# The expert stage at the end of a graph network kernel: experts in pairs, with the gate weights multiplied in ahead of the last products

## The chip, the cores and the metric

The kernel runs on one core of a Trainium2 chip. The metric is the device time of one execution in microseconds (us); lower is better. TensorE is called PE below, VectorE DVE, ScalarE ACT, GpSimd POOL; SP starts the large transfers.

## The reference

2500 nodes of 256 features pass through four layers, each added to its input: a relational graph layer over 80000 edges, a gated dense layer, two graph convolutions with batch norm, and a layer of experts. Only the last one is changed. With x the layer-normed rows (2500 x 256):

```
shared = relu(relu(x @ sW1 + sb1) @ sW2 + sb2) @ sW3 + sb3          # 256 -> 256 -> 128 -> 256
expert_e = relu(relu(x @ eW1[e] + eb1[e]) @ eW2[e] + eb2[e]) @ eW3[e] + eb3[e]   # 256 -> 128 -> 64 -> 256, 4 experts
gates = softmax(x @ gW + gb)
topv, topi = top_k(gates, 2)
w = softmax(topv)
out = x_before + shared + sum of w * expert over the two chosen experts
```

All is float32. The kernel computes all four experts for every node and gives the two that are not chosen the weight 0.

## The kernel before

The rows X stay in SBUF as 20 tiles of 125 nodes (`TP`), four tiles to a group of 500 (`TG`, `GN`), five groups (`G`). The order on each engine is written out by hand, with a semaphore for each kind of step; the loops over groups are hardware loops with the last group written out behind them. PSUM has eight banks, and each step names the bank it uses.

The last graph convolution ends, on PE, with the products of lines 1547 to 1555, one tile after another into banks 4 to 7, and on DVE with the rows of lines 939 to 944, which take the positive part and add it to X. The layer norm in front of the experts is `layernorm(g, 3)` on DVE (`ln_stats`: four statistics, their aggregates and the variance; then POOL's power, line 433; then `ln_apply`: four scalings into `nrm`), `ln_transposes` on PE (eight transposes into banks 0 and 1) and `ln_copy` on ACT, into `pT3`, the group turned so that features lie on partitions. For group 0 it comes after the last row of the graph layer (line 971).

Then comes `second_ffn`, once per group on each of three engines.
- PE (lines 1562 to 1600): gate logits, for each tile two products with 4 moving columns and one with a row of ones that adds the bias; six first products (two halves of the shared layer, four experts), each of 500 columns and two steps over the features, in banks 5 and 6 by turns; the transposes of the next group; the second products, one of the shared layer and one of 64 outputs for each expert, again in banks 5 and 6; then for each tile the shared layer's last product and four experts' last products. These five results lie apart in three banks, and there are two such sets (`M3`), so the third tile waits until the first has been read.
- ACT (lines 1222 to 1240): evicts each first and second product with bias and positive part, and does the two exponentials of the gates, the first behind the six evictions, the second behind the copies of the next group.
- DVE (lines 974 to 1018): first the layer norm of the next group, the shared bias `add_rows`, then the chain of small steps for the gates (softmax, the choice of two, the weights), each linked to the one before by a semaphore, and for each tile five linked steps: add the shared result, then add each expert's result times its weight.

Each expert's last bias is a 65th row of `eW3`, against a row of ones in `e2`, which POOL writes (line 516). SP loads the weights of the stage when the last statistics of the graph layer are done (lines 378 to 389), and stores a group when all its tiles are complete (line 393).

## Time and profile before

| | us |
|---|---|
| median of 3 runs | 1766.44 (1766.13 to 1771.22) |
| the profiled execution | 1766.23 |
| its span, first to last instruction | 1764.5 |
| PE busy | 1425.6 |
| DVE busy | 838.0 |
| ACT busy | 423.4 |
| POOL busy | 649.8 |
| mean granted PE clock | 0.945 |

The first 1576 us are the graph layers and the dense layer. Busy time of PE is modelled from the starts of its instructions, so it is near the length of any stretch in which PE issues without pause. A float32 product appears as two weight loads and two matmuls. A granted clock of 1.00 is 2.4 GHz, 0.50 is 1.2 GHz.

### The profile page before, as it was taken

To read this page: it belongs to the slowest core of one execution; us is meant where nothing else is said; L and a number is where in the kernel's file an instruction comes from. 1 tells how busy PE (TensorE), PEld (TensorE's weight loads), DVE (VectorE), ACT (ScalarE), POOL (GpSimd) and SP (SyncE) were. 2 spreads that over 40 slices of the span, in tenths; PEclk is the share of its full clock that TensorE was granted. 3 is DMA by queue.
4 is the path that set the end of the run, shared out by engine and by line. 5 is a ranking of instruction groups with operands and counts; after the bars stand their busy time and mean duration, and the time that the engine had idled before them with its cause. 6 is when DMAs were issued, how large, how long until landed. Compare 5 with 4: busy or idle time off the path is not lost.

```text
span 1764.5 us, 33810 instructions
## 1 busy us (share of the span) xinstructions
PE 1425.6 (81%) x5742; PEld 799.3 (45%) x5743; DVE 838.0 (47%) x2550; ACT 423.4 (24%) x1338; POOL 649.8 (37%) x695
## 2 busy tenths in 40 slices
PE   2766768888788787887887679895999799969997
PEld 1523334444445444454444436562444444455554
DVE  7355555565555455554545479715301500044444
ACT  3211222222222232222323131211001400132321
POOL 3377777777766565555545410000000000010000
PEclk7699999999999999999999899996999999988999
DMA  5344444444433343333323200000000000010000
GB/s 141 103 132 131 130 130 131 130 131 131 131 113 108 94 112 103 89 89 87 97 79 101 78 0 1 1 0 29 1 0 0 1 0 0 0 36 12 12 12 24
DMA packets 46231, 119.03 MB, mean 67 GB/s; under 512 B 12312, under 2 KB 25503, under 8 KB 46135
## 3 DMA queue, kind: packets, MB, share of 16 engines
q0 software_dynamic: 30480, 102.46, 21.0%
q1 hardware_dynamic: 15655, 15.65, 3.2%
q14 instruction: 79, 0.65, 0.1%
q8 instruction: 17, 0.28, 0.1%
HBM read 112.30 MB, written 5.76 MB: 67 GB/s over the span
## 4 chain that ended last, share of the span: by engine, by line
PE 43%; issue 23%; DVE 15%; POOL 7%; DMA 5%; DVEq 4%; ACT 2%; ACTq 2%; POOLq 0%; SPq 0%
PE bank L1367 9%; PE bank L1527 7%; POOL mid L450 6%; PE bank L1362 6%; PE bank L1392 5%; DMA mid<-h_table,slots 4%; PE bank L1576 3%; DVE rows L713 3%; PE bank L1456 2%; DVE rows L714 2%; DVE low L794 2%; DVE low L791 2%; PE bank L1446 2%; DVEq L727 1%; DVE X L1013 1%
## 5 line engine op out<-in xcount | busy, mean ns | idle before, releaser
L450 POOL DMA_INDIRECT mid<-h_table,slots x625 | 599.4, 959 | 344.2 <-ACT slots L1068 213.1
L1367 PE MATMUL bank<-mid,rows 128*100 x1552 | 481.9, 393 | 0.0
L1362 PE MATMUL bank<-rows,mid 128*128 128x500 bf16 x776 | 299.7, 386 | 203.8 <-DVE rows L713 114.7
L713 DVE TENSOR_SCALAR rows<-rows,low 128x500 bf16<-128x500 uint16 x776 | 290.4, 374 | 363.6 <-PE bank L1367 322.2
L1527 PE MATMUL bank<-adj,mid 125*128 (+1 forms) x1200 | 257.2, 376 | 10.4 <-DVE mid L874 9.8
L1362 PEld LDWEIGHTS bank<-rows,mid 128*128 x776 | 74.6, 96 | 421.4 <-issue 402.8
L1367 PEld LDWEIGHTS bank<-mid,rows 128*100 128x100 f32 x1552 | 222.5, 169 | 66.7 <-issue 14.3
L714 DVE SCALAR_TENSOR_TENSOR rows<-node_no,dst_of,low 128x100 f32 (+1 forms) x776 | 244.7, 315 | 0.0
L1068 ACT ACTIVATE slots<-src_of (+1 forms) x631 | 129.1, 205 | 387.8 <-PE bank L1367 310.4
L1527 PEld LDWEIGHTS bank<-adj,mid 125*128 (+1 forms) x1200 | 116.7, 97 | 150.4 <-DVE mid L874 10.1
L433 POOL TENSOR_TENSOR rstd<-veps,half 125x4 f32 (+1 forms) x20 | 20.2, 1010 | 349.0 <-DVE veps L549 349.0
L495 POOL TENSOR_TENSOR bn_rs<-bn_ve,half 128x2 f32<-128x2 f32 x3 | 2.1, 696 | 352.0 <-DVE bn_ve L847 352.0
L929 DVE COPY rows<-bank 128x500 f32<-128x500 f32 x8 | 5.1, 674 | 211.2 <-PE bank L1527 211.2
L1392 PE MATMUL bank<-rows,low 128*125 128x256 f32 x400 | 92.5, 387 | 2.5 <-ACT low L1110 2.5
L1392 PEld LDWEIGHTS bank<-rows,low 128*125 128x125 f32 x400 | 74.7, 190 | 18.3 <-issue 4.7
L1456 PE MATMUL bank<-mid,low 128*125 128x256 f32 x320 | 70.8, 382 | 2.5 <-ACT low L1152 2.5
L1110 ACT ACTIVATE low<-bank 128x200 f32<-128x200 f32 x100 | 34.1, 341 | 152.5 <-PE bank L1382 151.4
L1446 PE MATMUL bank<-rows,mid 128*128 (+1 forms) x160 | 68.3, 583 | 1.8 <-ACT low L1152 1.1
L1456 PEld LDWEIGHTS bank<-mid,low 128*125 128x125 f32 x320 | 60.2, 190 | 13.8 <-issue 3.3
L1093 ACT ACTIVATE adj<-bank 125x500 f32 (+1 forms) x100 | 60.9, 609 | 0.0
L1576 PE MATMUL bank<-adj 128*128 128x500 f32 x120 | 60.3, 665 | 0.0
L1191 ACT ACTIVATE rows<-bank 128x500 f32<-128x500 f32 x12 | 6.2, 587 | 217.1 <-PE bank L1527 217.1
(251 smaller groups left out, 1246.7 us busy)
## 6 DMA issues: line engine op xcount, KB each, us to landing
mid<-h_table,slots POOLq DMA_INDIRECT x625, 2.9
h_table<-adj SPq DMA_DIRECT2D x5, 560.0 KB
X<-in_x SPq DMA_DIRECT2D x5, 448.0 KB
out_dram<-X SPq DMA_DIRECT2D x5, 448.0 KB
mid<-in_L_ffn_w SPq DMA_DIRECT2D x2, 1024.0 KB
rows<-in_L_gnn_basis SPq DMA_DIRECT2D x1, 1024.0 KB
adj<-in_L_ffn_eW SPq DMA_DIRECT2D x1, 512.0 KB
h_table<-adj SPq DMA_DIRECT2D x5, 65.0 KB
```

Source lines behind the costliest of these rows:

```text
L450: pool.indirect_dma_start(ring[:, u, :], None, h_table, bass.IndirectOffsetOnAxis(slots[:, u:u + 1], 0)).then_inc(gathered[u], 16)
L713: nc.vector.tensor_scalar(hot_key[:, u, :], key_win[:, deep, :], key_of[:, c], None, ALU.is_equal).then_inc(key_hot, 1)
L714: nc.vector.scalar_tensor_tensor(out=hot_rel[:, u, :].rearrange("p (b n) -> p b n", b=NB), in0=node_no[:, bass.ds(g * GP, GP)].unsqueeze(1 ...
L1068: nc.scalar.activation(slots[:, bass.ds(v % RING, 1)], src_of[:, col], ACT.Copy).then_inc(slot_ok, 1)
L1093: nc.scalar.activation(AT[:, :, bass.ds(g * GP, GP)], bank[deep][0:TP, 0:KEYS].rearrange("p (s n) -> p s n", n=GP), ACT.Copy, accum_out=ov ...
L1362: mm(bank[deep][:, 0:KEYS], ring16[:, at, 2 * D:2 * ROW].rearrange("p a n -> p (a n)"), hot_key[:, u, :], start=new and u == 0, stop=True, ...
L1367: mm(bank[3 + deep][0:BW, 0:D], hot_rel[:, u, :], ring[:, at, 0:D].rearrange("p a n -> p (a n)"), start=new and u == 0, stop=True, skip_gr ...
L1392: mm(bank[7][0:TP, 0:D], sumT[:, k, b, :], basis[:, b, k, :], start=(b == 0 and k == 0), stop=False)
L1446: last = mm(bank[(m + 2) % 4][:, 0:GN], w1[:, k, m * P:(m + 1) * P], XT[:, k, bass.ds(g * GN, GN)], start=(k == 0), stop=(k == KD - 1))
L1456: last = mm(o, hT[:, m, j * TP:(j + 1) * TP], w2[:, m, :], start=(m == 0), stop=(m == HM - 1))
L1527: last = mm(bank[(5 * f + i) % 8][:, 0:GN], w, v, start=start and part == 0, stop=True, skip_group_check=True)
L1576: last = mm(bank[(5, 6)[m % 2]][:, 0:GN], w, pT3[:, k, :], start=(k == 0), stop=(k == KD - 1))
```

## The change

- Experts go in pairs: the 64 outputs of two experts lie one above the other in one bank, so `e2` has two parts of 128 rows and `eW3` two of 128 rows. The second products are one of the shared layer and two pairs.
- The gate weights are multiplied into `e2`: ACT writes each weight 64 times side by side (`w_rep`), PE turns that with the identity into banks 3 and 4 (`spread_w`), and DVE multiplies `e2` by the bank. The last products of a tile, one of the shared layer and two of the pairs, then sum in one region of PSUM, with four regions for the four tiles (`M3`), and DVE adds one result per tile to X.
- The experts' last biases are no longer a 65th row. DVE adds them from rows in SBUF, times the gate weight, four steps per tile, tile by tile in turns.
- The gate logits are computed turned (4 x 500), evicted by ACT with their bias, and turned back by four small products behind the second of the first products. ACT's exponentials come behind the third and fifth eviction.
- On DVE the layer norm of the next group is split: the statistics come behind the logits, the scalings behind the choice.
- The layer norm of group 0 comes ahead of the last four rows of the graph layer; PE transposes it before it waits for those rows. POOL's row of ones is gone.
- SP loads `eb3_rows` copied to 125 partitions.

The core of the diff (the removed lines of the loops over groups are cut; they are printed above):

```diff
-M3 = ((7, 5, 6), (2, 3, 4))
+M3 = (2, 7, 3, 4)
...
-        eW3 = adj.take(NE * D, EH2 + 1).rearrange("p (e n) -> p e n", e=NE)
+        eW3 = adj.take(NE // 2 * D).rearrange("p (q n) -> p q n", q=NE // 2)
...
-        e2 = adj.take(NE * GN, EH2 + 1).rearrange("p (k n) -> p k n", k=NE)
+        e2 = adj.take(NE // 2 * GN).rearrange("p (q n) -> p q n", q=NE // 2)
...
-        sb3_rows, gb_row = adj.take(D, TP), adj.take(NE, 1)
+        sb3_rows, gb_col = adj.take(D, TP), adj.take(1, NE)
+        eb3_rows = adj.take(NE * D, TP).rearrange("p (e n) -> p e n", e=NE)
+        lgT = adj.take(GN, NE)
+        w_rep = adj.take(TG * NE * EH2, TP).rearrange("p (t q n) -> p t q n", t=TG, q=NE // 2)
...
-                   (eW3[0:EH2, :, :], a["L1_ffn_eW3"].rearrange("e p n -> p e n")),
-                   (eW3[EH2:EH2 + 1, :, :], a["L1_ffn_eb3"].unsqueeze(0)),
+                   (eW3, a["L1_ffn_eW3"].rearrange("(q e) p n -> (e p) q n", e=2)),
+                   (eb3_rows, a["L1_ffn_eb3"].rearrange("e n -> (e n)").partition_broadcast(TP)),
                    (gW, a["L1_ffn_gW"].rearrange("(k p) n -> p k n", p=P)),
-                   (sb3_rows, a["L1_ffn_sb3"].partition_broadcast(TP)), (gb_row, a["L1_ffn_gb"].unsqueeze(0))]
+                   (sb3_rows, a["L1_ffn_sb3"].partition_broadcast(TP)), (gb_col, a["L1_ffn_gb"].unsqueeze(1))]
...
-                sp.wait_ge(o_ok, g * TG + (TG + 2))
+                sp.wait_ge(o_ok, g * TG + (TG + TG))
...
-            ln_root(0, 3)
-            pool.wait_ge(ln_rstd, 3 * G + 1)
-            pool.wait_ge(ld_moe, 16 * 10)
-            pool.memset(e2[EH2:EH2 + 1, :, :], 1.0).then_inc(e2_ones, 1)
-            pool.wait_ge(e2_ones, 1)
-            with pool.Fori(1, G) as g:
+            with pool.Fori(0, G) as g:
...
+                    def last_rows(g):
                         for j in range(TG):
                             dve.wait_ge(c2, g * TG + (NT + TG + j + 1))
                             xt = X[:, bass.ds(g * TG + j, 1), :].rearrange("p a d -> p (a d)")
                             nc.vector.scalar_tensor_tensor(out=xt, in0=bank[4 + j][0:TP, 0:D], scalar=0.0, in1=xt,
                                                            op0=ALU.max, op1=ALU.add).then_inc(c2e, 1)
+                    with dve.Fori(0, G - 1) as g:
+                        last_rows(g)
+                    dve.wait_ge(c2e, 4 + 2 * NT - TG)
+                    layernorm(0, 3)
+                    last_rows(G - 1)
...
+            def gate_logits(g):
                 dve.wait_ge(mg, g + 1)
                 logits = bank[7][0:TP, 0:TG * NE].rearrange("p (t e) -> p t e", t=TG)
...
                 link(nc.vector.tensor_reduce(gred[:, 0, :], logits, AX, ALU.max))
                 nc.vector.tensor_tensor(v3(0), logits, over_e(gred[:, 0, :]), ALU.subtract).then_inc(mg_ev, 1)
+            def gate_choice(g):
                 dve.wait_ge(mexp, g * 2 + 1)
                 link(nc.vector.tensor_reduce(gred[:, 1, :], v3(1), AX, ALU.add))
                 link(nc.vector.reciprocal(gred[:, 2, :], gred[:, 1, :]))
                 pe_ = v3(2).unsqueeze(3).to_broadcast([TP, TG, NE, NE])
                 pj_ = v3(2).unsqueeze(2).to_broadcast([TP, TG, NE, NE])
                 q4 = [pair[:, i, :].rearrange("p (t e j) -> p t e j", t=TG, e=NE) for i in range(2)]
...
+                order.step(nc.vector.tensor_reduce(gred[:, 3, :], v3(2), AX, ALU.max))
+                order.step(nc.vector.tensor_tensor(q4[1], pj_, pe_, ALU.is_equal))
+                link(nc.vector.tensor_tensor(q4[0], pj_, pe_, ALU.is_gt))
+                nc.vector.tensor_tensor(v3(5), v3(2), over_e(gred[:, 3, :]), ALU.subtract).then_inc(mg_ev, 1)
                 link(nc.vector.tensor_tensor(pair[:, 1, :], pair[:, 1, :], earlier[:, :], ALU.mult))
                 link(nc.vector.tensor_tensor(pair[:, 0, :], pair[:, 0, :], pair[:, 1, :], ALU.add))
                 link(nc.vector.tensor_reduce(v3(3), q4[0], AX, ALU.add))
...
+                link(nc.vector.tensor_scalar(v3(4), v3(3), 2.0, None, ALU.is_lt))
+            def gate_weights(g):
                 dve.wait_ge(mexp, g * 2 + 2)
                 link(nc.vector.tensor_tensor(v3(6), v3(6), v3(4), ALU.mult))
                 link(nc.vector.tensor_reduce(gred[:, 1, :], v3(6), AX, ALU.add))
                 link(nc.vector.reciprocal(gred[:, 2, :], gred[:, 1, :]))
...
+                nc.vector.tensor_tensor(v3(7), v3(6), over_e(gred[:, 2, :]), ALU.mult).then_inc(gate_ok, 1)
+                dve.wait_ge(gate_ok, g + 1)
+            GATE_STEPS, COMBINE_STEPS = 14, 1 + TG * NE
+            def second_ffn(g, more):
+                gate_logits(g)
+                if more:
+                    ln_stats(g + 1, 3)
+                gate_choice(g)
+                if more:
+                    ln_apply(g + 1, 3)
+                gate_weights(g)
+                add_rows(g, sb3_rows)
+                for e in range(NE):
+                    for j in range(TG):
+                        if e:
+                            dve.wait_ge(dve_order, order.at(order.k - (TG - 1)))
+                        if e == 2 and j % 2 == 0:
+                            q = j // 2
+                            dve.wait_ge(m2e, g * 3 + (q + 2))
+                            dve.wait_ge(spread_w, g * 2 + (q + 1))
+                            nc.vector.tensor_tensor(e2[:, q, :], e2[:, q, :], bank[3 + q][:, 0:GN], ALU.mult).then_inc(e2_ok, 1)
+                        xt = X[:, bass.ds(g * TG + j, 1), :].rearrange("p a d -> p (a d)")
+                        s = order.step(nc.vector.scalar_tensor_tensor(out=xt, in0=eb3_rows[:, e, :], scalar=small[:, 7, NE * j + e:NE * j + e + 1],
+                                                                      in1=xt, op0=ALU.mult, op1=ALU.add))
+                dve.wait_ge(dve_order, s)
                 for j in range(TG):
+                    dve.wait_ge(m3, g * TG + (j + 1))
                     xt = X[:, bass.ds(g * TG + j, 1), :].rearrange("p a d -> p (a d)")
...
+                    nc.vector.tensor_tensor(xt, xt, bank[M3[j]][0:TP, 0:D], ALU.add).then_inc(o_ok, 1)
...
+                act.wait_ge(lg, g + 1)
+                nc.scalar.activation(lgT, bank[2][0:NE, 0:GN], ACT.Identity, bias=gb_col).then_inc(lg_ev, 1)
                 for m in range(6):
                     act.wait_ge(m1, g * 6 + (m + 1))
                     dst, bias = (s1[:, m, :], sb1_col[:, m:m + 1]) if m < 2 else (e1[:, m - 2, :], eb1_col[:, m - 2:m - 1])
                     nc.scalar.activation(dst, bank[(5, 6)[m % 2]][:, 0:GN], ACT.Relu, bias=bias).then_inc(m1e, 1)
...
+                    if m == 2:
+                        act.wait_ge(mg_ev, g * 2 + 1)
+                        nc.scalar.activation(small[:, 1, :], small[:, 0, :], ACT.Exp).then_inc(mexp, 1)
+                    elif m == 4:
+                        act.wait_ge(mg_ev, g * 2 + 2)
+                        nc.scalar.activation(small[:, 6, :], small[:, 5, :], ACT.Exp).then_inc(mexp, 1)
                 if more:
                     ln_copy(g + 1, 3, lambda k: pT3[:, k, :])
...
+                act.wait_ge(gate_ok, g + 1)
+                nc.scalar.activation(w_rep.rearrange("p t q (i n) -> p (t q i) n", n=EH2),
+                                     small[:, 7, :].unsqueeze(2).to_broadcast([TP, TG * NE, EH2]), ACT.Copy).then_inc(rep_ok, 1)
+                act.wait_ge(m2, g * 3 + 1)
+                nc.scalar.activation(s2, bank[5][:, 0:GN], ACT.Relu, bias=sb2_col[:, :]).then_inc(m2e, 1)
+                for q in range(NE // 2):
+                    act.wait_ge(m2, g * 3 + (q + 2))
+                    nc.scalar.activation(e2[:, q, :], bank[6 - q][:, 0:GN], ACT.Relu, bias=eb2_col[:, q:q + 1]).then_inc(m2e, 1)
...
             ln_transposes(0, 3, 3 * KD * G)
+            pe.wait_ge(c2e, 4 + 2 * NT)
 
             def second_ffn(g, more):
 
                 pe.wait_ge(ln_ev, g * KD + (3 * KD * G + KD))
                 pe.wait_ge(o_ok, g * TG + 1)
...
+                for k in range(KD):
+                    last = mm(bank[2][0:NE, 0:GN], gW[:, k, :], pT3[:, k, :], start=(k == 0), stop=(k == KD - 1))
+                last.then_inc(lg, 1)
                 for m in range(6):
                     pe.wait_ge(m1e, g * 6 + (m + 1))
                     for k in range(KD):
                         w = sW1[:, k, m * P:(m + 1) * P] if m < 2 else eW1[:, m - 2, k, :]
                         last = mm(bank[(5, 6)[m % 2]][:, 0:GN], w, pT3[:, k, :], start=(k == 0), stop=(k == KD - 1))
                     last.then_inc(m1, 1)
+                    if m == 1:
+                        pe.wait_ge(lg_ev, g + 1)
+                        pe.wait_ge(o_ok, g * TG + 2)
+                        for j in range(TG):
+                            last = mm(bank[7][0:TP, j * NE:(j + 1) * NE], lgT[:, j * TP:(j + 1) * TP], ident[0:NE, 0:NE], start=True, stop=True)
+                        last.then_inc(mg, 1)
                 if more:
                     ln_transposes(g + 1, 3, g * KD + (3 * KD * G + KD))
+                pe.wait_ge(m1e, g * 6 + 7)
+                for k in range(KD):
+                    last = mm(bank[5][:, 0:GN], sW2[:, k, :], s1[:, k, :], start=(k == 0), stop=(k == KD - 1))
+                last.then_inc(m2, 1)
                 pe.wait_ge(m1e, g * 6 + 8)
...
+                for q in range(NE // 2):
+                    if q == 1:
+                        pe.wait_ge(m2e, g * 3 + 1)
+                    for i in range(2):
+                        last = mm(bank[6 - q][i * EH2:(i + 1) * EH2, 0:GN], eW2[:, 2 * q + i, :], e1[:, 2 * q + i, :], start=True, stop=True)
                     last.then_inc(m2, 1)
...
+                pe.wait_ge(rep_ok, g + 1)
+                pe.wait_ge(o_ok, g * TG + TG)
+                for q in range(NE // 2):
+                    for j in range(TG):
+                        last = mm(bank[3 + q][:, j * TP:(j + 1) * TP], w_rep[:, j, q, :], ident[0:TP, 0:TP], start=True, stop=True)
+                    last.then_inc(spread_w, 1)
+                pe.wait_ge(m2e, g * 3 + 1)
                 pe.wait_ge(mg_ev, g * 2 + 1)
                 for j in range(TG):
...
+                    if j >= 2:
+                        pe.wait_ge(e2_ok, g * 2 + (j - 1))
+                    mm(bank[M3[j]][0:TP, 0:D], s2[:, j * TP:(j + 1) * TP], sW3, start=True, stop=False)
+                for j in range(TG):
+                    for q in range(NE // 2):
+                        last = mm(bank[M3[j]][0:TP, 0:D], e2[:, q, j * TP:(j + 1) * TP], eW3[:, q, :], start=False, stop=(q == NE // 2 - 1))
                     last.then_inc(m3, 1)
```

## Rows read from the trace of the kernel before

**Rows 1.** The chain that ended last, shares by engine, from the page.
```profile
PE 43%; issue 23%; DVE 15%; POOL 7%; DMA 5%; DVEq 4%; ACT 2%; ACTq 2%; POOLq 0%; SPq 0%
```

**Rows 2.** Windows: stretch, length, busy us (instructions) by engine, clock, DMA share, GB/s.
```profile
1622.40:1655.70 33.30, 31.34 (x109) 18.00 (x109) 16.89 (x53) 9.87 (x16) 1.01 (x1) 0.95 0.05 16
1690.40:1725.10 34.70, 32.68 (x108) 19.57 (x109) 16.91 (x53) 8.59 (x15) 1.01 (x1) 0.90 0.05 15
1725.10:1760.50 35.40, 30.54 (x100) 16.99 (x100) 15.52 (x43) 7.53 (x13) 0.00 (x0) 0.94 0.05 15
1760.50:1764.50 4.00, 0.00 (x0) 0.00 (x0) 0.00 (x0) 0.00 (x0) 0.00 (x0) 0.50 0.45 128
```

**Rows 3.** Chain of the second group: start us, us, engine, line, pieces merged.
```profile
1623.32 0.53 PE bank L1569 x4
1623.85 0.30 PE bank L1570 x2
...
1625.82 11.97 PE bank L1576 x24
...
1646.22 1.74 PE bank L1598 x8
...
1648.44 0.50 DVE X L1013
1648.96 0.50 DVE X L1013
```

**Rows 4.** Timeline of the same group: start, us, engine, line, [idle before, releaser].
```profile
1624.85 1.40 DVE L541 BATCH_NORM_STATS2 stats<-X 125x6 f32 x4
...
1628.33 1.38 DVE L558 TENSOR_SCALAR low<-X,means,rstd 125x256 f32 x4 [1.23 <-POOL rstd L433]
...
1632.78 0.68 ACT L1226 ACTIVATE adj<-bank,eb_col 128x500 f32<-128x500 f32 x1 [1.00 <-PE bank L1576]
...
1637.61 1.02 PE L1282 MATMUL bank<-ident,low 125*128 125x125 f32 x8
...
1638.54 1.94 PE L1586 MATMUL bank<-adj 128*128 128x500 f32 x4
1638.62 0.17 DVE L985 TENSOR_REDUCE gred<-adj 125x4 f32<-125x16 f32 x1 [7.36 <-ACT adj L1228]
...
1640.70 0.17 DVE L1000 TENSOR_TENSOR adj<-adj,gred 125x16 f32<-125x16 f32 x1
...
1645.55 0.67 PE L1596 MATMUL bank<-adj 128*125 128x256 f32 x2 [0.95 <-ACT adj L1239]
```

**Rows 5.** Timeline of the hand-over from the graph layer to group 0.
```profile
1572.80 0.42 DVE L943 SCALAR_TENSOR_TENSOR X<-bank,X 125x256 f32 x1 [0.55 <-PE bank L1555]
...
1580.49 2.83 DVE L558 TENSOR_SCALAR low<-X,means,rstd 125x256 f32<-125x256 f32 x4 [1.12 <-issue]
...
1583.57 1.90 PE L1282 MATMUL bank<-ident,low 125*128 125x125 f32 x8 [7.02 <-DVE low L558]
...
1586.72 1.00 PE L1569 MATMUL bank<-adj 128*125 128x4 f32 x4 [1.24 <-ACT adj L1033]
```

**Rows 6.** Windows of 2 us: loads landed; clock at the hand-over and in two groups.
```profile
1562.00:1564.00 2.00, 2.00 (x12) 1.66 (x11) 0.85 (x2) 1.11 (x3) 0.00 (x0) 1.00 0.00 0
1580.00:1582.00 2.00, 0.00 (x0) 0.00 (x0) 1.51 (x1) 0.00 (x0) 1.94 (x2) 0.50 0.00 0
1628.00:1630.00 2.00, 2.00 (x3) 0.67 (x2) 1.67 (x5) 0.68 (x1) 0.19 (x1) 0.50 0.00 1
1662.00:1664.00 2.00, 2.00 (x4) 1.01 (x3) 2.00 (x4) 0.09 (x1) 0.00 (x0) 0.50 0.00 0
```

**Rows 7.** Prices of similar steps elsewhere: two timelines, a line's instructions, the page.
```profile
1118.37 1.67 DVE L811 SCALAR_TENSOR_TENSOR X<-mid,gate_w,X 125x256 f32 x4
...
1206.82 2.07 PE L1477 MATMUL bank<-ident,low 128*125 128x128 f32 x8 [4.32 <-DVE low L858]
...
L1166 ACT ACTIVATE mid<-rows x10: 1039/1056/1057, 1213.6 to 1403.6; - x9, 125x1024 bf16<-125x1024 f32 x1
...
L929 DVE COPY rows<-bank 128x500 f32<-128x500 f32 x8 | 5.1, 674 | 211.2 <-PE bank L1527 211.2
```

More of the change, by code:

```diff
@@ L304, in gnn_ffn_kernel @@
         bias_ok = sem("bias_ok")
[L306 to L307 removed]
+        m1, m1e, m2, m2e, mg, mg_ev, mexp, m3, o_ok, o_st, lg, lg_ev, gate_ok, rep_ok, spread_w, e2_ok = (sem(n) for n in (
+            "m1", "m1e", "m2", "m2e", "mg", "mg_ev", "mexp", "m3", "o_ok", "o_st", "lg", "lg_ev", "gate_ok", "rep_ok", "spread_w", "e2_ok"))
         def known(engine, reg, value, low, high):
@@ L938, in _ @@
                 if layer == 1:
-                    with dve.Fori(0, G) as g:
+                    def last_rows(g):
                         for j in range(TG):
@@ L1006, in second_ffn @@
                 for j in range(TG):
+                    dve.wait_ge(m3, g * TG + (j + 1))
                     xt = X[:, bass.ds(g * TG + j, 1), :].rearrange("p a d -> p (a d)")
-                    dve.wait_ge(m3, g * TG + (j + 1))
-                    shared, first, second = M3[j % 2]
-                    link(nc.vector.tensor_tensor(xt, xt, bank[shared][0:TP, 0:D], ALU.add))
-                    for e in range(NE):
-                        o = bank[(first, second)[e // 2]][0:TP, (e % 2) * D:(e % 2 + 1) * D]
-                        ins = nc.vector.scalar_tensor_tensor(out=xt, in0=o, scalar=small[:, 7, NE * j + e:NE * j + e + 1],
-                                                             in1=xt, op0=ALU.mult, op1=ALU.add)
-                        if e < NE - 1:
-                            link(ins)
-                        else:
-                            ins.then_inc(o_ok, 1)
@@ L1565, in second_ffn @@
                 pe.wait_ge(o_ok, g * TG + 1)
-                for j in range(TG):
-                    o = bank[7][0:TP, j * NE:(j + 1) * NE]
-                    for k in range(KD):
-                        mm(o, pT3[:, k, j * TP:(j + 1) * TP], gW[:, k, :], start=(k == 0), stop=False)
-                    last = mm(o, ones[0:1, 0:TP], gb_row, start=False, stop=True)
-                last.then_inc(mg, 1)
+                for k in range(KD):
+                    last = mm(bank[2][0:NE, 0:GN], gW[:, k, :], pT3[:, k, :], start=(k == 0), stop=(k == KD - 1))
+                last.then_inc(lg, 1)
                 for m in range(6):
@@ L1580, in second_ffn @@
+                for k in range(KD):
+                    last = mm(bank[5][:, 0:GN], sW2[:, k, :], s1[:, k, :], start=(k == 0), stop=(k == KD - 1))
+                last.then_inc(m2, 1)
                 pe.wait_ge(m1e, g * 6 + 8)
-                for m in range(5):
-                    if m >= 2:
-                        pe.wait_ge(m2e, g * 5 + (m - 1))
-                    if m == 0:
-                        for k in range(KD):
-                            last = mm(bank[5][:, 0:GN], sW2[:, k, :], s1[:, k, :], start=(k == 0), stop=(k == KD - 1))
-                    else:
-                        last = mm(bank[(5, 6)[m % 2]][0:EH2, 0:GN], eW2[:, m - 1, :], e1[:, m - 1, :], start=True, stop=True)
-                    last.then_inc(m2, 1)
@@ L1591, in second_ffn @@
+                pe.wait_ge(m2e, g * 3 + 1)
                 pe.wait_ge(mg_ev, g * 2 + 1)
                 for j in range(TG):
-                    shared, first, second = M3[j % 2]
-                    pe.wait_ge(o_ok, g * TG + (j + 1))
-                    o = bank[shared][0:TP, 0:D]
-                    mm(o, s2[:, j * TP:(j + 1) * TP], sW3, start=True, stop=True)
-                    for e in range(NE):
-                        last = mm(bank[(first, second)[e // 2]][0:TP, (e % 2) * D:(e % 2 + 1) * D], e2[:, e, j * TP:(j + 1) * TP],
-                                  eW3[:, e, :], start=True, stop=True)
+                    if j >= 2:
+                        pe.wait_ge(e2_ok, g * 2 + (j - 1))
+                    mm(bank[M3[j]][0:TP, 0:D], s2[:, j * TP:(j + 1) * TP], sW3, start=True, stop=False)
```

35 lines of the change are left out of this document (4 added, 31 removed).

## Prediction

> **What bounds the kernel now.** I first read the chain shares of the page [rows 1]: TensorE carries most of it. The change touches only what follows the last graph product, so I cut the end of the span into the groups of the expert stage [rows 2]. The reader is to see that its groups of 500 nodes take 33.3 to 35.4 us each, and that PE looks busy for 30 to 33 us of each while VectorE has 15 to 17, ScalarE 8 to 10. "Busy" is modelled, so I next followed the chain of one group, 1622.4 to 1655.7 [rows 3] and the timeline of the same group [rows 4]. At PE's full clock the group falls into:
> - logits: 8 products with 4 moving columns at 0.53/2 = 0.265 and 4 of one row at 0.30 [rows 3]: 3.3 us.
> - first products: ScalarE's evictions come every 0.68 + 1.00 = 1.68 us [rows 4], one per two products, so a 500-column product costs 0.84 and the twelve cost 10.1. The chain shows 11.97 [rows 3]; the 1.9 over is half clock, below.
> - eight transposes: 0.93 (1.02 with the last one's drain) [rows 4].
> - second products: 1638.5 to 1645.5 [rows 4], 7.0 us, with 6 x 0.84 = 5.0 of work. The rest is waiting for evictions of banks 5 and 6.
> - last products: 1645.55 to 1655.67, 10.1 us. PE needs five products of 1.74/4 = 0.435 per tile, 8.7 us in all, but VectorE adds five pieces per tile in series, a linked one every 0.52, 2.5 us a tile [rows 3]; the tiles share two sets of banks, so VectorE sets the pace. The products of tiles 2 and 3 and the next group's logits wait for it.
>
> Two things lie on top. At the hand-over, VectorE starts the layer norm of group 0 only after the very last row; its four scalings take 2.83 us instead of 1.38 [rows 4, 5], and PE stands still for 7.02, from 1576.55 to 1583.57 [rows 5]. Then the clock: it is at its lower level, 1.2 GHz, in that pause and again, in each later group, during or just behind the stretch of 4-column logits [rows 3, 6]. A mean of 0.95 over 33.3 us is 2 x 0.05 x 33.3 = 3.3 us at the lower level, one of 0.90 over 34.7 is 6.9 [rows 2]; in the last, 0.94 over 35.4, 4.2; one more is like the second. Half of that is lost: 10.7 us over the four later groups.
>
> **The change part by part.** Times in a group count from the start of its logits, t = 0, at the full clock.
>
> Logits. Removed: 12 small products, 3.3. Added: two 500-column products, 1.68; four turnings of a 4-row piece, each like the one-row product, 0.30, 1.2. PE 2.9, saved 0.4. The ScalarE eviction of the 4-row piece (at most 0.68 [rows 4]) falls under the first two expert products, so the turnings at t = 5.0 don't wait. Logits reach VectorE at t = 6.4 instead of 3.5.
>
> First products: same 10.1, ending at t = 12.9.
>
> Transposes of the next group. PE issues them at t = 12.9 as before, but VectorE must by then have run, from 6.4: logits 0.4; statistics of the next group 2.25 (1624.85 to 1628.33, less the 1.23 that it waits for POOL [rows 4]); the choice, 2.25 (1638.62 to 1640.87 [rows 4]); scaling 1.4. That makes t = 12.7. Cover and cost are equal to 0.2 us: I charge 0.2; each further 1 us on VectorE would cost 1 us here. The two exponentials move between ScalarE's evictions; what is queued behind the second (eviction of the sixth product, the copies) waits if VectorE's difference is late, but that is ready at t = 10.4 and the exponential's turn comes at 12.05. Free.
>
> Second products. sW2 at 13.9 to 15.6. ScalarE meanwhile has the copies of the transposes (two of 500 columns) and the replicated weights (125x1024), each at the 1.06 that a 125x1024 copy takes [rows 7], and s2's eviction 0.66: done at t = 17.0. First pair 15.6 to 17.3, second pair, which waits for s2's bank, 17.3 to 19.0. So four halves at 0.84 without a bubble: 5.0 against 7.0, saved 2.0. If the replicated weights took 2 us, the second pair would slip 0.7.
>
> Spread of the weights, new: 8 products of 125 weights x 125 columns. Nearest rows: the 128-column ones at the half clock, 8 instructions in 2.07, so 0.24 each and 0.12 at the full clock [rows 7]; the 4-column product with the same weights, 0.133 per instruction [rows 3]. An upper end is half of the 256-column product's 0.435 plus its weights, 0.4 a product. I take 0.27 a product, near the two rows: 2.1 us (bounds 1.9 to 3.2), to t = 21.1.
>
> Last products: 4 shared and 8 of a pair at 0.435: 5.2, against 10.1, saved 4.9. The gate for tile 3 is VectorE's multiplication of the second pair: its bank is complete at 21.3, e2 then takes 0.67 (128x500 out of a bank [rows 7]) behind two 0.4 steps, so ready at 22.4, where PE arrives at 22.4. I charge 0.1. PE ends at t = 26.4 to 26.6.
>
> VectorE. It does 16 additions of weighted biases from SBUF. Unlinked, four take 1.67 [rows 7], 0.4 each; by the linked price 0.52 [rows 3] they are the upper end. Sum: 0.4 + 2.25 + 2.25 + 1.4 + 0.8 (four linked small steps of 0.2) + 1.2 (the shared bias, four tiles at under 0.4) + 6.4 + 1.35 + 1.7 for the last additions = 17.8 us of work. It reaches the second pair's multiplication early (bias steps of two experts done at 18.0, spread ready at 20.2) and its last addition at t = 27.0, 0.5 behind PE; the next group needs only tile 0 by 26.6 (there at 25.2). So off the path, except for the final group, where 0.6 stands behind the last product (before, 2.5).
>
> A group is thus 1.7 + 10.1 + 1.2 + 0.2 + 1.0 + 5.0 + 2.1 + 5.2 + 0.1 = 26.6 us; the last one, without transposes, 25.4, + 0.6.
>
> Hand-over. The layer norm of group 0 now runs on VectorE behind tile 15, whose row is added by 1573.2 [rows 5]. Statistics and scaling take 3.5 + 1.4 [rows 4], to 1578.1; POOL's memset, which stood between the two layer norms, is gone; I take the scaling at 1.4, and at 2.8 as the upper end, 1.4 later. VectorE then adds the last four rows, 1.7, to 1579.8. PE transposes at 1578.1 to 1579.1 (1.90 if slow [rows 5]), ScalarE copies to 1580.3 or 1581.2. First logits at 1580.9 instead of 1586.7: 5.8 saved. What is added: the wait of PE for all rows, hidden by the copies; and 0.5 MB of replicated bias (125 x 1024 x 4 bytes) on the SP queue, behind the stage's other loads, which have landed by 1562 [rows 6], 16 us before first use.
>
> Sum: 1580.9 + 4 x 26.6 + 25.4 + 0.6 = 1713.3. From the last addition to the end of the span 4.0 us, the last row of [rows 2], outside it 1.7 (the profiled execution took 1766.23, and the median shown is 1766.44, so they agree to 0.2): 1719.0 at the full clock throughout.
>
> Clock. The long stretch of 4-column products is gone (1.2 us is left), and so are PE's pauses of 0.3 to 1 us. But the first group still starts behind two pauses of 1.4 us, and small products remain. I charge 2.5 for the first group and 2.5 for the other four together (bounds 1 and 17): **1724 us**, 42 less than before.
>
> One rule speaks of the pairs. By the rows, an expert's half product costs a full slot: its instructions are 0.42 apart like every 500-column one [rows 4]. The Trainium skill, TensorEngine Tiling (Array Packing), Key Properties, says that tiles operate independently, and TensorE: Matmul & The Clock Gate, Part 3, that outputs in different column groups run concurrently. No row of before has two halves at different output partitions, so neither is shown. What it would change is rival 1.
>
> **The rivals.**
> 1. The halves of a pair overlap in the array. Each product is two instructions; if the two of one expert stay in order and the other's first lies on them, a pair takes three slots of 0.42 and not four; if all overlap, two. The second pair must still wait for s2 (t = 17.0), so a group gains 0.7 to 1.1, five groups 3.3 to 5.3: 1719 to 1721, say 1720. For it: the outputs lie at partitions 0 and 64, of one bank, with the same reach. Against: all matmuls of the trace, 64-wide ones too, are in single file. Chance 0.25.
> 2. The clock still falls in every group as before: 10.7 us for the later four, and 3.4 for the first: 1719 + 14.1 = 1733. For it: low clock followed small products in every group [rows 6], and spread, turnings and transposes together make 4.3 us of them. Against: they are no longer in one stretch. Chance 0.2.
> 3. VectorE's chain sets the group: statistics and choice before the transposes late by 1 us, and the multiplication of the pair late by 0.5. 5 x 1.5 = 7.5: 1731. For it: a margin of 0.2 us. Chance 0.1.
> 4. Slower than before. Place: VectorE's 16 bias additions between the gate weights and the last products. Each waits by a register's value for the one four places back. If such a step cost not 0.4 but 1.4, they would take 22.4 us and not 6.4; less the 2.2 that VectorE waits for the spread, tile 0 would be added at t = 25.2 + 16.0 - 2.2 = 39.0, and the next group's logits wait for it: 1719 + 5 x 12.4 = 1781. It decides from 1.2 a step, where the nearest rows say 0.40 and 0.52 [rows 3, 7]. Chance 0.02.
>
> The forecast itself has 0.43.
>
> **How the numbers follow.** What a measurement of this kernel can tell from no change is about 0.3%, 5.3 us. Faster by more holds in the forecast and rivals 1 to 3, 0.98 less a little for what I have not thought of: 0.96; within it 0.015; slower 0.025. The range: below, full clock, and overlap at its most: 1719 - 5.3 = 1714, less 1 for the first clock term: 1713. Above, rivals 2 and a part of 3: 1737.
>
> **What would show it.** A group 26.5 to 28 us long; PE without pauses but for under 0.3 us at the transposes and at tile 3; last products in 5.2 us; first logits at 1581; four halves of a pair 0.42 apart in eight instructions (rival 1: 1.25 us or less a pair); spread in 2.1 us; the granted clock at 1.0 from the second group on (rival 2: stretches at 0.5 in each). The forecast is wrong if a group takes over 29 us, or if PE waits over 1 us for VectorE at any one place.

## The result, and the profile after

The changed kernel takes **1712.8 us** (median of 4 runs, 1711.95 to 1717.3), the kernel before 1766.5 beside it (1766.13 to 1771.22): ratio **0.9695**, 95% interval 0.9672 to 0.9719. The forecast was 1724, with a range of 1713 to 1737: the direction is right, but 53.7 us are saved where 42 were forecast, and the time lies 0.2 below the lower end of the range.

The profiled execution took 1711.95, its span 1710.3. The chain's shares on the page answer to [rows 1]:

```profile
PE 36%; issue 32%; DVE 14%; POOL 7%; DVEq 4%; DMA 4%; ACTq 1%; ACT 1%; POOLq 0%; SPq 0%
```

PE's share fell from 43% to 36%, some 140 us, and "issue" rose from 23% to 32%. That is more than the whole stage has gained (54.4, below), and what lies ahead of the stage takes the same time as before: in its first 1576 us the chain before has 8.0% on the products of line 1527 and 25.3% on "issue", the chain after has 34.1% on "issue". So the shares say how the chain was followed there and nothing of the change; the groups do. Windows of the changed kernel, columns as in [rows 2]: groups 1, 2 and 5.

```profile
1580.67:1605.90 25.23, 25.20 (x97) 13.66 (x98) 16.36 (x53) 11.32 (x17) 1.01 (x1) 1.00 0.00 1
1605.90:1631.10 25.20, 25.18 (x97) 13.65 (x96) 16.76 (x54) 10.15 (x16) 1.01 (x1) 1.00 0.07 20
1681.50:1706.30 24.80, 24.22 (x89) 12.88 (x88) 13.88 (x41) 7.92 (x13) 0.00 (x0) 1.00 0.07 21
```

A group takes 25.2 us instead of 33.3 to 35.7, PE is busy in all but 0.03 of it, VectorE's and ScalarE's work is much as in [rows 2] (it is off the path now), and the granted clock is 1.00 in all five. Only the last group, 24.7 us long, has PE idle for 0.58: there VectorE's bias additions and multiplications carry the chain up to the shared product of the last tile.

```profile
1696.14 3.26 DVE X L1030 x8
...
1701.62 0.70 PE bank L1627 x2
```

Behind the last group stand 4.0 us, as before. The chain of the changed kernel, from the last graph product through the second group, answers to [rows 3] and [rows 5]:

```profile
1576.76 1.62 issue
1578.38 1.06 PE bank L1304 x8
1579.95 0.59 ACT adj L1050
1580.67 1.84 PE bank L1589 x4
...
1605.96 1.77 PE bank L1589 x4
1607.73 3.55 PE bank L1595 x8
1611.28 0.96 PE bank L1601 x8
1612.24 6.90 PE bank L1595 x16
1619.15 0.85 PE bank L1304 x8
1620.00 1.68 PE bank L1607 x4
1621.68 2.04 PE bank L1614 x8
1623.73 1.98 PE bank L1620 x16
1625.70 1.30 PE bank L1627 x6
1627.02 0.70 PE bank L1627 x2
1627.72 3.45 PE bank L1630 x16
1631.17 1.77 PE bank L1589 x4
```

The group is one unbroken line of PE pieces: logits, two of the first products, turnings, the other four, transposes, sW2, **both pairs in 2.04**, spread, shared products, pair products. From the timeline of the same group, answering to [rows 4]:

```profile
1617.45 1.38 DVE L556 TENSOR_SCALAR low<-X,means,rstd 125x256 f32 x4 [0.30 <-DVE adj L999]
...
1618.98 1.02 PE L1304 MATMUL bank<-ident,low 125*128 125x125 f32 x8
...
1620.96 3.25 DVE L1030 SCALAR_TENSOR_TENSOR X<-adj,X 125x256 f32 x8
...
1621.61 2.11 PE L1614 MATMUL bank<-adj 128*64 128x500 f32 x8
1621.93 0.68 ACT L1258 ACTIVATE adj<-bank,sb_col 128x500 f32<-128x500 f32 x1
...
1626.30 0.67 DVE L1028 TENSOR_TENSOR adj<-adj,bank 128x500 f32<-128x500 f32 x1
...
1627.02 0.29 PEld L1627 LDWEIGHTS bank<-adj 128*125 128x125 f32 x2 [0.43 <-DVE adj L1028]
```

PE has no wait in the row of the transposes. Two short waits are left: that of the second pair for ScalarE's eviction of s2, which ends at 1622.61 (0.2 us, inside the 2.04), and that at tile 3 for the second multiplication, which ends at 1626.97 (0.3 us).

The stage, from the end of the last graph product (1576.55 before, 1576.76 after) to the end of the span, went from 187.95 us to 133.5. Worked out from windows at the borders of the groups (length times clock gives the time at the full clock; the clock is shown to 0.01, so such a sum is good to some 0.5 us), against the same terms of the forecast:

| us saved in the stage | forecast | measured | from |
|---|---|---|---|
| groups' work at the full clock | 26.0 | 32.8 | before 158.4 (sum of length x clock), after 125.6; forecast 4 x 26.6 + 26.0 |
| clock | 10.4 | 15.4 | before 173.8 - 158.4, after 0; forecast left 5.0 |
| hand-over to the first logits | 5.8 | 6.3 | 10.17 to 3.91 |
| sum | 42.2 | 54.4 | |

What comes before the stage is not touched by the change, but its end varies: over the twelve profiled executions of the changed kernel and its variants below it lay between 1575.4 and 1580.4. So the variants are compared by the length of the stage in their traces, beside their times.

### The profile page after: what moved, and what is told of

It reads as the page before. It is cut to its first block, busy times and chain, and to the rows that moved or that the text cites. A ratio compares the mean times of both kernels' runs of the same rounds, so it can differ in the third digit from the quotient of the medians.

```text
span 1710.3 us, 33676 instructions
## 1 busy us (share of the span) xinstructions
PE 1389.1 (81%) x5682; PEld 771.9 (45%) x5683; DVE 839.0 (49%) x2560; ACT 424.6 (25%) x1338; POOL 647.9 (38%) x694
## 4 chain that ended last, share of the span: by engine, by line
PE 36%; issue 32%; DVE 14%; POOL 7%; DVEq 4%; DMA 4%; ACTq 1%; ACT 1%; POOLq 0%; SPq 0%
PE bank L1389 9%; POOL mid L453 6%; PE bank L1384 6%; PE bank L1414 5%; DMA mid<-h_table,slots 4%; DVE rows L711 3%; PE bank L1595 3%; PE bank L1478 2%; DVE rows L712 2%; DVE low L792 2%; DVEq L725 2%; DVE low L789 2%; PE bank L1468 2%; PE bank L1576 1%; PE bank L1630 1%
## 5 line engine op out<-in xcount | busy, mean ns | idle before, releaser
L1549 PE MATMUL bank<-adj,mid 125*128 (+1 forms) x1200 | 257.3, 376 | 10.4 <-DVE mid L872 9.8
L1549 PEld LDWEIGHTS bank<-adj,mid 125*128 (+1 forms) x1200 | 116.6, 97 | 150.5 <-DVE mid L872 10.1
L1127 ACT ACTIVATE low<-bank 128x200 f32<-128x200 f32 x100 | 34.1, 341 | 152.7 <-PE bank L1404 151.6
L1576 PE MATMUL bank<-low 128*125 128x256 f32 x160 | 43.4, 406 | 17.8 <-ACT low L1221 17.8
```

Source lines behind the costliest of these rows:

```text
L1549: last = mm(bank[(5 * f + i) % 8][:, 0:GN], w, v, start=start and part == 0, stop=True, skip_group_check=True)
L1576: mm(o, zs[:, j // 2, k, j % 2 * TP:(j % 2 + 1) * TP], gw[:, 2 * layer + 1, k, :], start=(k == 0), stop=False)
```

## The experiments

Each was timed beside the kernel before (medians 1766.7 and 1767.1), and each has one profiled execution. "Stage" is the length just defined; the changed kernel's is 133.5, and 135.2 in a second execution. Differences in time of a few us are hardly clear of the noise: of the variants below built on the changed kernel, only the last three have a ratio whose interval lies wholly outside its 0.9672 to 0.9719 (that of the small logits begins where it ends). So the smaller effects rest on the rows of the traces.

**Do the halves of a pair overlap, and is it because of their places?** Both halves go to the same 64 partitions (the second overwrites the first's result); nothing else differs.

```
-  last = mm(bank[6 - q][i * EH2:(i + 1) * EH2, 0:GN], eW2[:, 2 * q + i, :], e1[:, 2 * q + i, :], ...)
+  last = mm(bank[6 - q][0:EH2, 0:GN], eW2[:, 2 * q + i, :], e1[:, 2 * q + i, :], ...)
```

> From the changed kernel (1712.8 us), with the second expert's half of each pair written to the same partitions 0 to 63 as the first (its result overwrites the first's; partitions 64 to 127 keep old contents). Same instructions, waits and sizes. Theory A, the halves overlap in the array because they lie in different column groups: now they go in single file, first pair 1.7 us instead of 0.84, the second likewise, less the 0.2 by which it waits for s2: +1.3 to 1.7 us a group, 1719.5 us (6.5 to 8 more). Theory B, the short pairs come from something else in the new order: 1712.8, and 8 instructions still take about 1.8 to 2.0 us.

1721.8 us, ratio 0.9736 (0.9711 to 0.9761); stage 141.0. The chain in a group (L1607 sW2, L1614 the pairs, L1620 the spread):

```profile
1596.62 1.68 PE bank L1607 x4
1598.30 3.50 PE bank L1614 x8
1601.80 1.98 PE bank L1620 x16
```

3.50 against 2.04: 1.46 a group, 7.3 in five, and the stage is 7.5 longer. The same eight instructions, with the same weights and columns, cost little over half when their outputs lie at partitions 0 and 64 of the bank (1.83 of 3.50 where the second pair needn't wait for s2, in the last variant below). In the trace after, the first products of the two halves start 0.01 us apart, at 1621.61 and 1621.62; with one place they start 0.42 apart. So the overlap is complete and it is the output's place that allows it. That both halves write the same region here is not what keeps them in single file: in the kernel before, two experts' products of line 1588 go to different banks, both at partitions 0 to 63, and the last of one and the first of the next start 0.42 apart (1642.21 and 1642.63). The Trainium skill's TensorEngine Tiling (Array Packing), Key Properties, says that tiles operate independently; this trace agrees, 2.04 against 3.50 us.

**Is it the 4-column products that lower the clock?** Two runs, from both sides. In the first, the logits of the changed kernel go back to the 12 small products a group of the kernel before, with no turning.

```
-  for k in range(KD):
-      last = mm(bank[2][0:NE, 0:GN], gW[:, k, :], pT3[:, k, :], ...)
+  for j in range(TG):
+      for k in range(KD):
+          mm(o, pT3[:, k, j * TP:(j + 1) * TP], gW[:, k, :], ...)
+      last = mm(o, ones[0:1, 0:TP], gb_row, ...)
```

> The changed kernel with the gate logits computed as before the change: eight products of 4 moving columns and four of one row ahead of the first products, nothing turned. Theory A, the clock fell before because of this stretch: it falls again in each group, 3.4 or 6.8 us at 1.2 GHz each, so 5 x 0.6 for the logits themselves and 8 to 17 for the clock: 1724 to 1733 us. Theory B, it fell only together with the pauses of PE that the other parts removed: the granted clock stays at 1.0 and the time is 1715 to 1716.

1723.1 us, ratio 0.9743 (0.9719 to 0.9768); stage 144.8, 11.3 longer. First and last of the small products in the chain of a group, the first products behind them, and windows of 2 us:

```profile
1609.48 0.33 PE bank L1590 x4
...
1612.31 0.30 PE bank L1591 x2
1612.62 11.95 PE bank L1597 x24
```
```profile
1612.00:1614.00 2.00, 2.00 (x8) 1.24 (x9) 1.31 (x6) 0.00 (x0) 0.00 (x0) 0.77 0.47 139
1614.00:1616.00 2.00, 2.00 (x4) 0.89 (x3) 1.06 (x8) 0.21 (x1) 0.68 (x1) 0.50 0.00 0
```

PE passes from the last products to the small ones and on to the 500-column ones without a pause, yet behind 3.1 us of small products the clock falls from 2.4 to 1.2 GHz, in every group. The twelve first products take 11.95 where the changed kernel takes 3.55 + 6.90 = 10.45 for the same ones: 1.5 a group is clock, and only 0.4 is work (logits 3.13 instead of 2.73). In the first group, behind the pauses of the hand-over, some 3 us are clock. Together about 9 of the 11.3 are clock, and 2 are work. The eight instructions that turn the logits back in the changed kernel have 4 moving columns too, for 0.96 us, and the clock holds 1.00 through it; what in the longer stretch makes the difference, no run separates.

In the second run, the kernel before gets the turned logits and nothing else of the change.

```
-  for j in range(TG):
-      for k in range(KD):
-          mm(o, pT3[:, k, j * TP:(j + 1) * TP], gW[:, k, :], start=(k == 0), stop=False)
-      last = mm(o, ones[0:1, 0:TP], gb_row, start=False, stop=True)
+  for k in range(KD):
+      last = mm(bank[0][0:NE, 0:GN], gW[:, k, :], pT3[:, k, :], ...)
...
+  if m == 1:
+      pe.wait_ge(lg_ev, g + 1)
+      for j in range(TG):
+          last = mm(bank[7][0:TP, j * NE:(j + 1) * NE], lgT[:, j * TP:(j + 1) * TP], ident[0:NE, 0:NE], ...)
```

> The kernel before (1766.5 us) with one part of the change alone: logits turned (two 500-column products into bank 0, evicted by ScalarE with the bias, four small turnings behind the second of the first products). All its pauses of PE stay. Theory A, the stretch of 4-column products brought the clock down: it stays at 1.0 in the four later groups, 10.7 us back, and 5 x 0.6 for the logits, perhaps 1.7 in the first: 1751 to 1753 us. Theory B, the pauses do it as well: the clock still falls in each group, 1763 us.

1754.8 us, ratio 0.9933 (0.9908 to 0.9959); stage 175.1, 12.9 shorter than before. A window over the second group, to be read against [rows 2]; the next 33 us have the same clock and the same 31.04 of PE:

```profile
1622.00:1655.00 33.00, 31.04 (x102) 15.72 (x101) 18.58 (x56) 11.00 (x18) 1.01 (x1) 1.00 0.05 16
```

A group is 31.2 long with all of PE's waits of 0.3 to 1 us still in it, and the clock stays at 1.00. So the waits inside a group, by themselves, cost no clock; the small products did. Nearly all of the 12.9 is clock: over the five groups, length times what the clock lacks of 1.00 falls from 15.4 us to 3.1, and these are in the first group, behind the pause of 7 us.

**The hand-over.** The layer norm of group 0 goes back behind the very last row; POOL's memset is not brought back.

```
-  dve.wait_ge(c2e, 4 + 2 * NT - TG)
-  layernorm(0, 3)
   last_rows(G - 1)
+  dve.wait_ge(c2e, 4 + 2 * NT)
+  layernorm(0, 3)
```

> The changed kernel with the layer norm of group 0 after the very last row of the graph layer again, without POOL's memset. First logits at about 1585 to 1586.4 instead of 1580.7. Theory A, the clock falls in the pause of 5 to 6 us and stays low into the first group: 1718 + 2 to 3 = 1720 to 1722 us. Theory B, the clock doesn't matter there: 1718. The four scalings: 1.4 us if the memset was what made them slow, 2.8 if not.

1718.4 us, ratio 0.9719 (0.9694 to 0.9743); stage 140.1, 6.6 longer. Its chain and VectorE's scalings:

```profile
1575.88 5.41 issue
1581.30 1.91 PE bank L1304 x8
...
1584.44 3.49 PE bank L1589 x4
1587.93 3.84 PE bank L1595 x8
```
```profile
1579.81 1.38 DVE L556 TENSOR_SCALAR low<-X,means,rstd 125x256 f32<-125x256 f32 x4 [1.22 <-issue]
```

The first logits are 8.56 behind the last graph product, not 3.91 (4.65 lost), and logits and first products behind a pause of 5.4 run at half clock for their first part, 7.33 against 5.39 (1.94 lost). The scalings take 1.38 with no memset beside them, 2.83 with it [rows 4, 5]. POOL's memset and the chain of the kernel before show where: three of the four scalings start only when the memset is over, at 1582.21.

```profile
1580.45 1.76 POOL L516 MEMSET adj<- 1x2000 f32 x1
1582.28 1.05 DVE low L558 x3
```

That part of the hand-over's gain goes with the memset that went (no run put it back). The first logits came when expected and the clock did fall in the pause; the two losses sum to 6.6 in the stage, and the median is 5.6 longer, a little under the 7 to 9 expected of both.

**How thin is VectorE's cover before the transposes?** An idle addition of 125x1024 (1.23 us) ahead of the scalings.

```
+  order.step(nc.vector.tensor_tensor(spare, eb3_rows, eb3_rows, ALU.add))
   ln_apply(g + 1, 3)
```

> The changed kernel with one idle addition of 125x1024 (1.24 us) on VectorE ahead of the scalings of the next group, in the four groups that have one. Theory A, the scalings were ready only about 0.15 us before PE's transposes, as the trace after has it: each group grows by 1.1, 4.4 in all, 1717.2 us. Theory B, there is slack elsewhere that takes it up: 1712.8 to 1713.5.

1714.2 us, ratio 0.9696 (0.9675 to 0.9717), in time not to be told from the changed kernel; stage 136.8, 3.3 longer.

```profile
1616.63 1.23 DVE L1018 TENSOR_TENSOR adj<-adj 125x1024 f32<-125x1024 f32 x1
1617.77 1.38 DVE L557 TENSOR_SCALAR low<-X,means,rstd 125x256 f32 x4
...
1619.20 1.07 PE L1306 MATMUL bank<-ident,low 125*128 125x125 f32 x8 [0.62 <-DVE low L557]
```

Four groups lose 3.3 / 4 = 0.82 each of the 1.23 put in, so 0.4 had room. Nearly all of that room was on VectorE itself: in the changed kernel it stands idle for 0.30 ahead of the scalings (1617.45 above), and with the addition the scalings start 0.88 later in the group (12.37 behind its start, not 11.49). Between the end of the scalings and PE's need of them almost nothing was left. The forecast had VectorE 0.2 ahead of PE and charged 0.2; measured, PE waited for nothing.

**What do the 16 bias additions cost?** They are left out of the computation.

```
-  s = order.step(nc.vector.scalar_tensor_tensor(out=xt, in0=eb3_rows[:, e, :], scalar=small[...], in1=xt, ...))
```

> The changed kernel without the 16 steps per group that add the experts' last biases (left out of the result). 6.5 us of VectorE's work go in each group. Theory A, they lie wholly beside PE's work: same time, 1712.8 within 0.7. Theory B, they set the multiplication of the pairs or the last additions: 1 us a group less, 1708 or lower.

1711.9 us, ratio 0.9683 (0.9660 to 0.9705); stage 132.0, 1.5 shorter, which is less than two executions of one kernel can differ by (below), so the row decides. The chain: the shared products (L1621) without the wait at tile 3.

```profile
1601.42 1.73 PE bank L1621 x8
```

1.73 against 2.00: 0.3 a group is all that the additions cost, through the order in which VectorE comes to the second multiplication.

**Does the changed kernel repeat?** It was run once more.

> The changed kernel itself once more, as the yardstick of this set: 1712.8 us; from the end of the last graph product to the end of the span 133.5, whatever the length of what lies ahead of it.

1713.3 us, ratio 0.9687 (0.9669 to 0.9704); its profiled execution took 1717.2, with the last graph product at 1580.43 and a stage of 135.2, 1.7 longer than expected. In this execution the clock fell at the hand-over: the first logits in the chain, and a window,

```profile
1584.35 3.48 PE bank L1589 x4
```
```profile
1584.00:1586.00 2.00, 1.65 (x3) 0.26 (x4) 0.00 (x0) 1.49 (x2) 0.00 (x0) 0.57 0.00 0
```

The same pauses of 1.6 and 1.2 us kept the clock in one execution and lost it, for 1.7 us, in another.

**Going on from there.** Five more kernels, built on what the ones before had shown. First, the two halves of the logits over k go to partitions 0 to 3 and 32 to 35, and the turning matrix, with two ones in a column, adds them.

```
-  last = mm(bank[2][0:NE, 0:GN], gW[:, k, :], pT3[:, k, :], start=(k == 0), stop=(k == KD - 1))
+  last = mm(bank[2][32 * k:32 * k + NE, 0:GN], gW[:, k, :], pT3[:, k, :], start=True, stop=True)
```

> The changed kernel with the two 500-column logits products (the two halves of the features) no longer summed in one region but written to partitions 0 to 3 and 32 to 35 of the bank; ScalarE evicts 36 rows, and the turning products sum the two by a matrix with two ones a column. Theory A, products in different column groups overlap: 1.77 us become 0.9 to 1.0, 5 x 0.85 less: 1708.5 us. Theory B, they do not: 1712.8.

1708.2 us, ratio 0.9668 (0.9641 to 0.9694); stage 129.4, 4.1 shorter. In a group:

```profile
1604.51 0.94 PE bank L1595 x4
```

0.94 instead of 1.77: 0.83 x 5 = 4.2. Outputs 4 wide overlap as well as outputs 64 wide.

Second, the layer norm of group 0 is cut: statistics behind tile 11, scalings behind tile 15, PE's transposes in the middle of the last four tiles' products.

```
-  with dve.Fori(0, G - 1) as g:
+  with dve.Fori(0, G - 2) as g:
       last_rows(g)
+  ln_stats(0, 3)
+  last_rows(G - 2)
+  ln_apply(0, 3)
   last_rows(G - 1)
...
+  if layer == 1 and j == 2 and isinstance(g, int):
+      ln_transposes(0, 3, 3 * KD * G)
```

> The changed kernel with the hand-over taken further: statistics of group 0 behind tile 11's row, scalings behind tile 15's, its transposes on PE in the middle of the last four tiles of the graph layer. PE's two pauses (1.6 and 1.2 us) shrink to one of 0.7; the transposes' 0.9 stays on PE. First logits 2.3 us earlier: 1710.5 us. Rival: VectorE falls behind in the graph layer by 2 us, its banks come free late, and PE waits there instead: 1712.8 or more.

1711.1 us, ratio 0.9681 (0.9659 to 0.9703). Its last graph product ends 0.93 later for the transposes put ahead of it, so the stage to compare is 130.3 + 0.9 = 131.2, 2.3 shorter:

```profile
1573.19 0.93 PE bank L1306 x8
...
1576.12 0.43 DVE X L941
1576.55 0.33 issue
1576.88 1.84 PE bank L1596 x4
```

Third, both together:

> The changed kernel with the hand-over between the last graph rows and the logits products in two column groups together. They act in different places, so they should add: 2.3 and 4.2 us less in the stage, 1706.3 us. Rival: the logits now end sooner, VectorE gets no more time ahead of the transposes, and part of the gain stays there: 1708.

1707.0 us, ratio 0.9652 (0.9635 to 0.9670); stage 127.2 by the same count, 6.3 shorter: 4.1 + 2.3, they add up.

Fourth, on that, VectorE's second multiplication stands one bias addition behind the first, instead of two.

```
-  if e == 2 and j % 2 == 0:
-      q = j // 2
+  if e == 2 and j < NE // 2:
+      q = j
```

> The same, and VectorE's second multiplication of e2 right behind the first and the first bias step, instead of behind two steps. The wait of PE ahead of tile 3's products (about 0.3 us a group in the trace of the changed kernel) goes: 1.3 us less than with both, 1705. Rival: VectorE waits for the second half of the spread instead, and its last additions come later: no gain.

**1703.8 us**, ratio 0.9643 (0.9624 to 0.9662), against which the changed kernel's 0.9672 to 0.9719 stands apart: this one beats both kernels. From the one before it (1707.0) it can't be told in time; its stage is 125.6, 1.6 less, and the shared products' row is 1.73, as without any bias addition.

```profile
1620.93 1.73 PE bank L1640 x8
```

Last, ScalarE evicts s2 ahead of the replicated weights, so that the second pair has nothing to wait for.

```
   ln_copy(g + 1, 3, lambda k: pT3[:, k, :])
+  act.wait_ge(m2, g * 3 + 1)
+  nc.scalar.activation(s2, bank[5][:, 0:GN], ACT.Relu, bias=sb2_col[:, :]).then_inc(m2e, 1)
   act.wait_ge(gate_ok, g + 1)
```

> The same again, and ScalarE evicts s2 before it writes the replicated weights. PE's second pair no longer waits for s2 (0.2 us a group): 1 us less, 1704. Rival: the replicated weights are late for the spread by as much, or more: no gain or up to 2 us more.

1705.3 us, ratio 0.9649 (0.9632 to 0.9666): in time not to be told from the one before. In the trace it does what it should, 1.83 for the pairs where 2.04 stood, and the stage is 124.9.

```profile
1591.49 1.83 PE bank L1627 x8
```

## Why the prediction was wrong, and what of it was right

The direction and most of the size follow from the forecast's own steps: PE without gaps, VectorE off the path, the layer norm ahead of the last rows. The time missed the range all the same, by 0.2 us, which is less than two executions differ by; what needs an account is the distance to the forecast. In the stage the forecast has 12.2 us too much (54.4 saved against 42.2; 11.2 in the median). Where they lie, part by part of a group (the second, by the starts of PE's rows):

| part | forecast | measured |
|---|---|---|
| logits | 1.7 | 1.77 |
| first products | 10.1 | 10.36 |
| turnings | 1.2 | 0.96 |
| transposes, and their wait | 1.0 + 0.2 | 0.86 + 0 |
| second products | 5.0 | 1.77 + 2.05 = 3.82 |
| spread | 2.1 | 1.88 |
| last products, and their wait | 5.2 + 0.1 | 5.56, wait in it |
| group | 26.6 | 25.21 |

Four groups: 5.6 too much; the last group 26.0 against 24.7: 1.3; the hand-over 4.35 against 3.91: 0.4; the clock 5.0 against 0. Sum 12.3.

**The step that failed** is "an expert's half product costs a full slot", and with it "four halves at 0.84 without a bubble: 5.0 against 7.0". The same-place variant shows both the price that the forecast had used (3.50 for two pairs) and that the places of the outputs make the difference: 1.46 a group, 7.3 in all. The table shows only 1.18, because most of the rest went the other way in the same row: where the width of the outputs changes, a product starts 0.51 behind the last one and not 0.42, once at the first pair and once at the spread. The 10.36 of the first products holds more of the kind.

```profile
1621.10 0.58 PE L1607 MATMUL bank<-adj 128*128 128x500 f32 x1
1621.61 2.11 PE L1614 MATMUL bank<-adj 128*64 128x500 f32 x8
```

Rival 1 named this mechanism and gave it 0.25, on the ground that all matmuls of the trace are in single file; but none of them had its output at other partitions than its neighbour's, so that was a row about something else. Rival 1 was also mis-sized: the second pair's wait for s2 was to cap its gain at 0.7 to 1.1 a group. With s2 ready at t = 16.7 (ScalarE's row starts at 1621.93, in a group that begins at 1605.9, and lasts 0.68), not 17.0, the wait left is 0.2, which the variant with s2 first takes away (1.83).

This is also why the range missed. Its lower end was the full clock throughout and the overlap "at its most", 1719 - 5.3. With the 7.3 that was measured the same sum gives 1711.7, and the profiled execution took 1711.95.

**The clock term** was the other: 5.0 charged, nothing found in one profiled execution and 1.7 in the second. (For the kernel before, rival 2's 3.4 for the first group was low as well: 0.87 over 35.68 us is 4.6.) "PE's pauses of 0.3 to 1 us" stood beside the small products as a cause. The kernel before with turned logits keeps those pauses and holds 1.00; the changed kernel with small logits has none and falls. Rival 2, by which turnings, transposes and spread would do in three stretches what the logits did in one, did not happen: they take 3.7 us of a group at a clock of 1.00. The charge for the first group was of the right kind, that for the other four was not.

**Small terms.** The wait at tile 3 was named at the right place and mis-sized: 0.3, not 0.1, by the two variants without it. VectorE was in time for the transposes, with 0.4 of room where the forecast had charged 0.2; rival 3, which lived on that margin, did not happen, though the idle addition shows that it was real: of 1.23 us on VectorE, 0.82 came through in every group that has transposes (the one amount that was tried). The bias additions take 3.25 for eight, 0.41 each, as in [rows 7]; rival 4 needed 1.2. The scalings at the hand-over took 1.38, as chosen, and not the 2.8 of the upper end. The last group took 24.7, not 26.0, although VectorE, and not PE, carried its chain before the last products. The spread lies by the two rows that it was taken from, far from its upper end of 3.2. The tail of 4.0 was right.

## What to carry to other kernels

When a trace has no row of the new arrangement (outputs at other partitions), "all others run in single file" is not a row against it: give the mechanism its own chance and its full size. Where PE never pauses and the clock still falls, look at what PE did just before: here it was a stretch of small products, and putting two long ones and four short turnings in its place took 12.9 us off the stage of the kernel before, some 12 of them clock. And after a bound has moved to PE without a gap, ask which products could lie beside each other: 0.83 us a group was left in the logits. A range that rests on a cap (a wait, an eviction) moves with it: here a cap of 1.1 us a group where 1.46 was measured put the lower end too high.

## What the runs showed of the hardware

- Two pairs of f32 products with the same 128 rows and 500 columns, outputs at partitions 0 and 64: both pairs in 1.83 (no wait) to 2.04 us, 3.50 when both halves go to one place. Outputs in different banks at the same partitions don't overlap: 0.42 from start to start (kernel before). With outputs 4 wide at partitions 0 and 32: 0.94 against 1.77.
- Where the output width changes (128 to 64, 64 to 128, 4 to 128), the next product starts 0.51 behind the last one of 500 columns, against 0.42 between equal ones.
- Behind 3.1 us of products with 4 moving columns or one row the clock fell from 2.4 to 1.2 GHz with PE busy throughout, in every group; in groups with PE's waits of up to 1 us, but without that stretch, it stayed at 2.4.
- The clock at the hand-over is not fixed by the program: with the same two pauses of 1.6 and 1.2 us it stayed at 2.4 in one execution and fell in another.
- Four f32 scalings of 125x256 on VectorE: 2.83 us with a memset of 1.76 on POOL beside them (three of the four start when it is over), 1.38 without.
- Why the part before the stage ends up to 5 us apart between executions no run asks; it stays open.
